# Gate logits of a graph-and-experts kernel: four tiles transposed at once, products three and six strips later, gate reading PSUM

## The chip, the cores and the metric

One Trainium2 chip, one of its NeuronCores. The metric is the device time of one execution in microseconds (us); a median of several runs is given. Lines are those of the kernel's source as the profile names them (L1235 is line 1235). PE is the matrix engine (TensorE), DVE the vector engine, ACT the scalar engine, POOL GpSimd, SP the engine that only issues DMAs here.

## The reference

The input is `x` (3125 nodes, 256 features) and 103125 edges. A graph layer runs twice over the same edges (a hypergraph convolution, PReLU), and an expert layer follows:

```python
x = x + gnn(layernorm(x), W1, b1, W2, b2, prelu_a, edges)      # two convolutions
xf = layernorm(x)
probs = softmax(xf @ gate_w + gate_b)                          # 8 experts
top2_vals, top2_idx = top_k(probs, 2)
cw = zeros.at[node, top2_idx].add(top2_vals)
out = sum over experts e of cw[:, e] * (gelu(xf @ W1[e] + b1[e]) @ W2[e] + b2[e])
x = x + out
```

The change touches `xf @ gate_w + gate_b`, the gate's logits, and the order of the work around them.

## The kernel before

The nodes are 25 tiles of 128 rows (`NT`), and the hyperedges 25 strips of 125 (`NS`). The edges are turned into dense count matrices, so that each graph convolution is a set of matmuls. The stage that the change is in is the last of these, `tensor_second_product`: for each block of node tiles it sums over all 25 strips, with four f16 matmuls for a strip (L1170). The 25 tiles form seven blocks, `BLOCKS`: blocks 0 to 4 of four tiles (512 columns wide), block 5 of three (384) and block 6 of two (256). Ahead of each strip loop the block's counts are loaded by SP in two halves (strips 0 to 12, and the rest).

Between the strips of block `bi`, PE does work for earlier blocks, at places written out by hand (L1174 to L1179):

- after strip 2: `tensor_logits(bi - 2)` (L1213). It takes four tiles of finished, normed rows (`ybuf`), one after another: two transposes for a tile into PSUM (L1235), a copy into `ycol` by ACT (`scalar_columns`, L973; two slots), two logical products with the gate's weights, four instructions for a tile (L1221), and a copy of the 8 logits of each row out of PSUM into `logit_acc` by DVE (`vector_logits`, L1768). The transposes of a tile wait for the DVE copy of the tile two before, as both use bank 6 or 7.
- after strip 4: `tensor_weights(bi - 1)`, four f32 matmuls for a tile (L1210), 16 for a full block.
- after strip 17: `tensor_ranks(bi - 2)`, two small products (L1250, L1251) that count how many rows chose each expert.

The other engines have orders of their own, which `vector_program`, `scalar_program` and `pool_program` write out. For each `bi`, DVE does `vector_logits` and `vector_gate` of group `bi - 2` (L1783 to L1827: softmax, choice of two experts, with one exponential by ACT at L978), then `vector_second_layer(bi - 1)` (L1680 to L1718: bias, PReLU, residual, layer norm; its last instruction makes the `ybuf` rows that the next block's logits take), then `vector_places(bi - 2)` (L1840 to L1863: the row numbers to send to). The first five instructions of the places (L1840, L1842) read the ranks out of PSUM and raise `s_ranks_out`. In block 5 `vector_dispatch` follows (L1875 to L1905). In the first blocks the addition to `xt` inside the second layer is done by POOL (`pool_finish`, L726), and DVE waits for it ahead of its statistics (L1706). Block 6 does the addition on DVE.

POOL, for each `bi` up to 5: `pool_parts` (L733, four loads of expert weights), `pool_finish(bi - 1)` (L726, L729), `pool_send(bi - 2)` (L743, eight indirect DMAs that store four tiles of rows at the places that their experts read). ACT, for each `bi`: columns, exponential, the residual's rows (L940), the norm's root (L945), the f16 halves of the rows (L952), then the block's two copies out of PSUM (`scalar_block`, L931).

Behind the strips come 56 expert tiles (`tensor_experts`). SP gathers their rows (`sync_gather`, L653). It may start when the first half of block 6 is summed and the sends of tiles 0 to 15 have landed; behind four gathers SP issues the last part of the experts' bias rows (L578), once block 6 is summed. The first expert tile's bias addition on DVE (L2029) waits for that part.

Of the kernel before, what the change touches and what calls it, by code (L numbers as in the profile page):

```python
# [6 lines left out]
ACT = mybir.ActivationFunctionType  # L7
# [6 lines left out]
P = 128  # L14
# [22 lines left out]
def gnn_moe_kernel(nc, x, src, dst, gW1, gb1, gW2, gb2, prelu_a, gate_w, gate_b, W1, b1, W2, b2, out):  # L37
    N, D = x.shape
    E = src.shape[0]
    NE, _, H = W1.shape  # L40
    NT = -(-N // P)
    TAIL = N - (NT - 1) * P
    NG = N // GROUP
    NS = NG // STRIP_GROUPS
# [3 lines left out]
    FB = D // P  # L48
# [30 lines left out]
    with ExitStack() as ctx:  # L79
# [3 lines left out]
        def sig(name):  # L83
            return ctx.enter_context(nc.semaphore(name))
# [34 lines left out]
        ident_f = sb("ident_f", [P, P], F32)  # L119
# [209 lines left out]

        s_ynorm, s_u, s_x_added, s_var2, s_std2 = [sig(n) for n in ("residual_rows", "layer_rows", "x_added", "variances_2", "deviations_2")]  # L330
        s_y, s_y_high, s_y_rest = sig("y_rows"), sig("y_high"), sig("y_rest")
        s_y_turned, s_ycol, s_logits, s_logits_out = sig("y_turned"), sig("y_copied"), sig("logits_summed"), sig("logits_copied")
# [19 lines left out]
        NB = len(BLOCKS)  # L352
# [6 lines left out]
        FIRST_HALF_AT = 16  # L359
        SENDS_AT = {6: (16, 17), 7: (17, 18), 8: (18, 19), 9: (19, 20), 15: (20, 22), 16: (22, 24), 17: (24, 25)}  # L360
        TWICE = 2
        BACK_FROM = FTILES + A_TILES + 5
        IN_LOOP = (ETILES + 2 - BACK_FROM) // 2

# [601 lines left out]
                e.activation(ycol[:, a % 2, :], ps[:, 7, a % 2 * D:(a % 2 + 1) * D], ACT.Copy).then_inc(s_ycol, 1)  # L966

        def scalar_columns(e, bi):
            for a in range(*TILES[bi]):
                e.wait_ge(s_y_turned, a + 1)  # L970
                if a >= 2:
                    e.wait_ge(s_logits, a - 1)
                e.activation(ycol[:, a % 2, :], ps[:, 6 + a % 2, 0:D], ACT.Copy).then_inc(s_ycol, 1)  # L973

        def scalar_gate(e, bi):
            bn = GATES[bi][1]
# [180 lines left out]
        def tensor_second_product(e):  # L1157
            e.wait_ge(s_rest, 2 * NS)
            for bi, (b0, bn) in enumerate(BLOCKS):
                n = NB + bi  # L1160
                w = bn * P
                if bi >= 2:
                    e.wait_ge(s_p2_out, 2 * (bi - 1))
                for hi, (s0, s1) in enumerate(HALVES):
                    h = n * 2 + hi
                    e.wait_ge(s_block[h % 3], 16 * (h // 3 + 1))
                    for s in range(s0, s1):
                        for fb in range(FB):
                            for part in range(2):
                                ins = e.matmul(ps[:, 2 * (n % 2) + fb, 0:w], ef[0:SROWS, s, part * LOW + fb * P:part * LOW + (fb + 1) * P],  # L1170
                                               block_slot(h)[0:SROWS, s - s0, 0:w], start=s == 0 and part == 0, stop=s == NS - 1 and part == 1)
                                if fb == FB - 1 and part == 1 and s == s1 - 1:
                                    ins.then_inc(s_p2, 1)
                        if s == 2 and bi >= 2:  # L1174
                            tensor_logits(e, bi - 2)
                        if s == 4 and bi >= 1:
                            tensor_weights(e, bi - 1)
                        if s == 17 and bi >= 2:
                            tensor_ranks(e, bi - 2)  # L1179

        def y_tile(a):
# [31 lines left out]
        def tensor_logits(e, bi):  # L1213
            b0, b1_ = TILES[bi]

            def product(a):
                e.wait_ge(s_ycol, a + 1)
                if a == 0:
                    e.wait_ge(s_gate_scaled, 1)
                for fb in range(FB):  # L1220
                    ins = e.matmul(ps[:, 6 + a % 2, D:D + NE], ycol[:, a % 2, fb * P:(fb + 1) * P], gatew[:, fb, :], start=fb == 0, stop=fb == FB - 1)  # L1221
                ins.then_inc(s_logits, 1)

            if bi >= 1:
                e.wait_ge(s_ranks_out, bi)
            for a in range(b0, b1_):
                if a - 2 >= b0:
                    product(a - 2)
                e.wait_ge(s_y, a + 1)
                if a >= 2:  # L1230
                    e.wait_ge(s_logits_out, a - 1)
                else:
                    e.wait_ge(s_rest, 2 * NS)
                for fb in range(FB):
                    ins = e.transpose(ps[:, 6 + a % 2, fb * P:(fb + 1) * P], ybuf[:, a % 4, fb * P:(fb + 1) * P], ident_f[:, :])  # L1235
                ins.then_inc(s_y_turned, 1)
            for a in range(max(b0, b1_ - 2), b1_):
                product(a)

        def rank_bank(g):  # L1240
            return 6 + g % 2 if g < NGATE - 2 else 7

        def tensor_ranks(e, g):
            b0, bn = GATES[g]
            bank, n = rank_bank(g), bn * NE
            ph = pick_h[:, 0:bn, :].rearrange("p a k -> p (a k)")
            e.wait_ge(s_picked, g + 1)
            if g < NGATE - 1:
                e.wait_ge(s_logits_out, b0 + bn)
            e.matmul(ps[:, bank, 256:256 + n], tri_h[:, :], ph, start=True, stop=True)  # L1250
            e.matmul(ps[:, bank, 320:320 + n], ones_sq[:, :], ph, start=True, stop=True).then_inc(s_ranked, 1)  # L1251

# [102 lines left out]
        def vector_program(e):  # L1355
# [114 lines left out]
                vector_both_rest(e, s, v, settle)  # L1470
            for bi in range(NB):
                if bi >= 2:
                    vector_logits(e, bi - 2, v)
# [287 lines left out]
            for _ in vector_dispatch_rest(e, v, settle):  # L1761
                yield

        def vector_logits(e, bi, v):
            b0, b1_ = TILES[bi]
            for a in range(b0, b1_):
                e.wait_ge(s_logits, a + 1)
                e.tensor_copy(logit_acc[:, a - b0, :], ps[:, 6 + a % 2, D:D + NE]).then_inc(s_logits_out, 1)  # L1768

        def vector_gate(e, bi, v, settle):  # L1770
            b0, bn = GATES[bi]
            shp3, shp4 = [P, bn, NE], [P, bn, NE, NE]
# [1 line left out]
            ca, cb = cmp_a[:, 0:bn], cmp_b[:, 0:bn]  # L1774
            per_node = rd[:, 0:bn].rearrange("p (a o) -> p a o", o=1).broadcast_to(shp3)
            low = lower[:, :, :].rearrange("p (o k) n -> p o k n", o=1).broadcast_to(shp4)
            if bi < NGATE - 1:
                e.wait_ge(s_logits_out, b0 + bn)
                logits = logit_acc[:, 0:bn, :]
            else:  # L1780
                e.wait_ge(s_logits, NT)
                logits = ps[:, 5, 0:bn * NE].rearrange("p (a k) -> p a k", k=NE)
            e.tensor_tensor(p3, logits, gatebr[:, :].rearrange("p (o k) -> p o k", o=1).broadcast_to(shp3), ALU.add).then_inc(vstep, v.one())  # L1783
            settle()
            e.tensor_reduce(rd[:, 0:bn], p3, AX.X, ALU.max).then_inc(vstep, v.one())
# [330 lines left out]
```

## Time and profile before

| what | value |
|---|---|
| median of 3 runs | 1033.16 us (1032.57 to 1036.2) |
| the profiled execution, its own time | 1034.11 us |
| its span from first to last instruction | 1032.3 us |
| PE busy | 956.0 us (93%) |
| DVE busy | 627.4 us (61%) |
| ACT busy | 428.4 us (41%) |
| POOL busy | 187.6 us (18%) |
| mean granted TensorE clock | 0.969 |

Times in the rows further down are us from the span's start, lengths of one instruction are ns only where it says so. A row of a timeline gives start, length from the first start to the last end, engine, line, operation and tiles, and how many instructions are merged; brackets give the idle time of the engine ahead of it and what ended it. PEclk is the granted clock of TensorE in that stretch: 1.00 is 2.4 GHz, 0.50 is 1.2 GHz. The ends of matmuls are modelled.

### The profile page before, as it was taken

The numbers are of one execution on the slowest core, as the hardware profiler recorded it, in microseconds if no ns is written. First come the engines' busy times: TensorE is split into PE (matmuls) and PEld (weight loads), VectorE is DVE, ScalarE is ACT, GpSimd is POOL, SyncE is SP. The second block draws the span as 40 slices with busy tenths as digits, with TensorE's granted clock in tenths as the row PEclk, the third lists the DMA queues.
The fourth block names the chain that finished last, engine by engine and source line by source line (L and its number), as shares of the span: only waits on it lengthen the run. The fifth ranks groups of instructions, "written<-read, shape, count | busy, mean of one in ns | idle before, by whom it ended". The sixth has DMA issues, their size and how long they took to land.

```text
span 1032.3 us, 21062 instructions
## 1 busy us (share of the span) xinstructions
PE 956.0 (93%) x7666; PEld 692.6 (67%) x7666; DVE 627.4 (61%) x1672; ACT 428.4 (41%) x774; POOL 187.6 (18%) x230
## 2 busy tenths in 40 slices
PE   4788999999998999999999999999998899899991
PEld 1567989898987888886444445455566676577771
DVE  8876878778784354465111110467667678866785
ACT  5575878878675011111000001213233474455552
POOL 2200000000000011111000000335554044633321
PEclk9899999999999999999999999999998999999996
DMA  8553565656634687776444473626552422242555
GB/s 278 193 214 133 189 232 207 224 211 214 243 153 165 209 277 274 268 243 236 154 159 157 140 256 128 209 82 231 189 188 73 155 91 90 84 116 79 176 164 180
DMA packets 101807, 187.40 MB, mean 182 GB/s; under 512 B 7358, under 2 KB 78526, under 8 KB 101446
## 3 DMA queue, kind: packets, MB, share of 16 engines
q1 hardware_dynamic: 82598, 134.00, 37.6%
q0 software_dynamic: 15584, 48.56, 13.6%
q10 hardware_dynamic: 3520, 3.42, 1.1%
q8 instruction: 67, 1.10, 0.4%
q14 instruction: 38, 0.31, 0.1%
HBM read 109.07 MB, written 76.88 MB: 180 GB/s over the span
## 4 chain that ended last, share of the span: by engine, by line
PE 81%; DVE 11%; DMA 3%; issue 2%; ACT 1%; SPq 0%; POOL 0%; DVEq 0%; ACTq 0%; POOLq 0%
PE ps L1151 14%; PE ps L1086 13%; PE ps L1123 12%; PE ps L1170 12%; PE ps L1318 7%; PE ps L1298 6%; PE ps L1053 6%; PE ps L1117 3%; PE ps L1210 2%; PE ps L1308 2%; PE ps L997 2%; DVE blocks L1442 2%; DVE blocks L1440 2%; PE ps L1287 1%; DMA xt<-x 1%
## 5 line engine op out<-in xcount | busy, mean ns | idle before, releaser
L1123 PE MATMUL ps<-region 128*128 128x257 f16 x1250 | 165.2, 273 | 0.0
L1151 PE MATMUL ps<-ef,blocks 125*128 125x257 f16 x1250 | 141.8, 276 | 3.8 <-issue 3.8
L1170 PE MATMUL ps<-blocks,ef 125*128 125x512 f16 (+2 forms) x700 | 142.9, 366 | 1.6 <-DVE ef L1625 1.6
L1151 PEld LDWEIGHTS ps<-ef,blocks 125*128 125x128 f16 x1250 | 123.1, 99 | 22.5 <-issue 4.1
L1086 PE MATMUL ps<-region 128*128 128x512 f16 x625 | 135.9, 379 | 1.1 <-DVE ef L1625 1.1
L1123 PEld LDWEIGHTS ps<-region 128*128 128x128 f16 x1250 | 115.1, 98 | 12.1
L779 ACT ACTIVATE region<-ps 128x500 f16<-128x500 f32 (+1 forms) x175 | 95.6, 546 | 63.0 <-PE ps L1053 59.3
L1170 PEld LDWEIGHTS ps<-blocks,ef 125*128 125x128 f16 x700 | 69.4, 100 | 69.5 <-issue 4.1
L1086 PEld LDWEIGHTS ps<-region 128*128 128x128 f16 x625 | 60.9, 98 | 75.7 <-issue 1.6
L1442 DVE TENSOR_TENSOR blocks<-edge_cols,iota_h 128x1024 f16<-128x1024 f16 (+1 forms) x175 | 109.6, 626 | 0.0
L1053 PE MATMUL ps<-blocks 128*128 128x125 f16 x1250 | 101.3, 220 | 8.5 <-DVE blocks L1442 6.2
L1440 DVE TENSOR_TENSOR blocks<-edge_cols,region 128x1000 f16<-128x1000 f16 (+1 forms) x175 | 107.7, 615 | 0.0
L1053 PEld LDWEIGHTS ps<-blocks 128*128 128x128 f16 x1250 | 84.7, 98 | 20.7 <-DVE blocks L1442 15.4
L1318 PE MATMUL ps<-region,blocks 128*128 x672 | 85.2, 276 | 5.4 <-DVE ef L2044 5.1
L917 ACT ACTIVATE region<-ps 128x896 f16<-128x896 f16 (+1 forms) x100 | 83.2, 832 | 3.1 <-PE ps L1117 3.0
L1298 PE MATMUL ps<-region,blocks 128*128 x336 | 82.3, 381 | 2.3 <-ACT blocks L959 1.1
L714 POOL DMA_INDIRECT rows_of_picks<-ef,blocks x56 | 54.3, 970 | 139.6 <-DVE ef L2044 138.4
L1622 DVE SCALAR_TENSOR_TENSOR work<-ps,binv,ef 125x256 f32<-125x256 f32 x25 | 12.1, 483 | 108.7 <-ACT ef L808 108.7
L1318 PEld LDWEIGHTS ps<-region,blocks 128*128 128x128 f16 x672 | 65.1, 98 | 16.6 <-issue 7.5
L803 ACT ACTIVATE region<-stage,sW 128x1024 f16<-128x1024 f32 x16 | 18.3, 1148 | 127.8 <-DMA stage<-L_ffn_W 124.7
L959 ACT ACTIVATE blocks<-ps 128x512 f16<-128x512 f16 x56 | 33.4, 597 | 90.4 <-PE ps L1287 90.3
L808 ACT ACTIVATE ef<-ps,binv 125x256 f16<-125x256 f32 x25 | 11.8, 474 | 124.1 <-PE ps L1086 124.0
(302 smaller groups left out, 1223.9 us busy)
## 6 DMA issues: line engine op xcount, KB each, us to landing
ounts_src_side_then_rows<-region SPq DMA_DIRECT2D x25, 800.0 KB, 4.6
counts_dst_side<-region SPq DMA_DIRECT2D x25, 800.0 KB, 3.4
region<-ounts_src_side_then_rows SPq DMA_DIRECT2D x25, 800.0 KB, 4.3
blocks<-counts_dst_side SPq DMA_DIRECT2D x10, 1664.0 KB, 10.3
stage<-L_ffn_W POOLq DMA_DIRECT2D x32, 512.0 KB, 5.4
blocks<-counts_dst_side SPq DMA_DIRECT2D x10, 1536.0 KB, 6.5
weights_split<-region POOLq DMA_DIRECT2D x16, 512.0 KB, 5.2
region<-weights_split POOLq DMA_DIRECT2D x16, 512.0 KB, 6.0
```

The lines of the kernel that those rows point to most:

```text
L714: e.indirect_dma_start(out=picked_dram, out_offset=bass.IndirectOffsetOnAxis(ap=to_row[:, t % 8:t % 8 + 1], axis=0), in_=yo[:, t % 4, :], ...
L779: e.activation(side[:, s % 2, :, q0 * GROUP:(q0 + qn) * GROUP].rearrange("p a (g j) -> p a g j", j=GROUP), ps[:, QUAD_BANKS[n % 3], 0:qn * ...
L917: e.activation(strips[:, 2 + s % 2, a0 * P:(a0 + an) * P], bank_h(2 + k % 2)[:, 0:an * P], ACT.Copy).then_inc(s_turned_out, 1)
L1053: ins = e.matmul(ps[:, bank, k * GC:(k + 1) * GC], ohQ[:, n % OH_RING, k, :, r], ohA[:, n % OH_RING, k, 0:GC, r], start=r == 0, stop=r == 1)
L1086: ins = e.matmul(ps[:, 6 + s_ % 2, 0:2 * D], side[:, s_ % 4, a, :], feat[:, a, 0:2 * D], start=a == 0, stop=a == NT - 1)
L1123: ins = e.matmul(ps[:, 4 + s % 2, 0:n], counts[:, a, :], feat[:, a, at:at + n], start=a == 0 and at == 0, stop=a == NT - 1 and at == LOW, ...
L1151: ins = e.matmul(ps[:, node_bank(b0 + k), 0:n], block_slot(h)[0:SROWS, s - s0, k * P:(k + 1) * P], ef[0:SROWS, s, at:at + n], start=s == 0 ...
L1170: ins = e.matmul(ps[:, 2 * (n % 2) + fb, 0:w], ef[0:SROWS, s, part * LOW + fb * P:part * LOW + (fb + 1) * P], block_slot(h)[0:SROWS, s - s ...
L1298: ins = e.matmul(ps[:, b, :], xcol[:, b, (xp * FB + fb) * P:(xp * FB + fb + 1) * P], region[:, bass.ds(offset[t] + (wp * FB + fb) * H, H)] ...
L1318: ins = e.matmul(result_slot(t), hcol[:, b, hp, hb * P:(hb + 1) * P], region[:, bass.ds(offset[t] + 2 * FB * H + (wp * HB + hb) * D, D)], ...
L1440: e.tensor_tensor(ohA[:, ring, 0:qn, 0:GC, :], codeT[:, g0:g0 + qn, :].rearrange("p g (o r) -> p g o r", o=1).broadcast_to([P, qn, GC, 2]) ...
L1442: e.tensor_tensor(ohQ[:, ring, 0:qn, :, :], placeT[:, g0:g0 + qn, :].rearrange("p g (o r) -> p g o r", o=1).broadcast_to([P, qn, P, 2]), i ...
```

## The change

PE's `tensor_logits` is split. `tensor_turns` transposes all four tiles after strip 2, into banks 6 and 7 side by side; it waits for all four rows of `ybuf` and for the ranks of the group before. `tensor_logits` now holds the products of two tiles; it is called after strips 5 and 8 in blocks 2 to 4, and after strips 3 and 4 in blocks 5 and 6 (in strip 4, ahead of the weights' product). All logits of a group land side by side in bank 6, and the gate's first instruction reads them from there, so the 20 DVE copies and their semaphore go. The ranks always use bank 7; in block 6 they are formed after strip 24 in place of 17. ACT's copies are the same 20, and the last of each group wait for products of the first two tiles.

```diff
+        LOGITS_AT = [(5, 8) if bi < NB - 2 else (3, 4) for bi in range(NB)]
...
         def scalar_columns(e, bi):
-            for a in range(*TILES[bi]):
-                e.wait_ge(s_y_turned, a + 1)
+            b0, bn = GATES[bi]
+            for k in range(bn):
+                a = b0 + k
+                e.wait_ge(s_y_turned, a + 1 if k % 2 else a + 2)
                 if a >= 2:
                     e.wait_ge(s_logits, a - 1)
-                e.activation(ycol[:, a % 2, :], ps[:, 6 + a % 2, 0:D], ACT.Copy).then_inc(s_ycol, 1)
+                e.activation(ycol[:, a % 2, :], turned_tile(k), ACT.Copy).then_inc(s_ycol, 1)
...
                         if s == 2 and bi >= 2:
-                            tensor_logits(e, bi - 2)
+                            tensor_turns(e, bi - 2)
+                        if bi >= 2 and s in LOGITS_AT[bi]:
+                            tensor_logits(e, bi - 2, LOGITS_AT[bi].index(s))
                         if s == 4 and bi >= 1:
                             tensor_weights(e, bi - 1)
-                        if s == 17 and bi >= 2:
+                        if s == (17 if bi < NB - 1 else NS - 1) and bi >= 2:
                             tensor_ranks(e, bi - 2)
...
+        def tensor_turns(e, g):
+            b0, bn = GATES[g]
+            e.wait_ge(s_y, b0 + bn)
+            if g >= 1:
+                e.wait_ge(s_ranks_out, g)
+            else:
+                e.wait_ge(s_rest, 2 * NS)
+            for k in range(bn):
                 for fb in range(FB):
+                    ins = e.transpose(turned_tile(k)[:, fb * P:(fb + 1) * P], ybuf[:, (b0 + k) % 4, fb * P:(fb + 1) * P], ident_f[:, :])
+                ins.then_inc(s_y_turned, 1)
+
+        def turned_tile(k):
+            return ps[:, 6 + k // 2, k % 2 * D:(k % 2 + 1) * D]
+
+        def tensor_logits(e, g, half):
+            b0 = GATES[g][0]
+            if g == 0 and half == 0:
+                e.wait_ge(s_gate_scaled, 1)
+            e.wait_ge(s_ycol, b0 + 2 * half + 2)
+            for k in (2 * half, 2 * half + 1):
+                a = b0 + k
+                for fb in range(FB):
+                    ins = e.matmul(ps[:, 6, k * NE:(k + 1) * NE], ycol[:, a % 2, fb * P:(fb + 1) * P], gatew[:, fb, :], start=fb == 0, stop=fb == FB - 1)
                 ins.then_inc(s_logits, 1)
...
         def rank_bank(g):
-            return 6 + g % 2 if g < NGATE - 2 else 7
+            return 7
...
-        def vector_logits(e, bi, v):
-            b0, b1_ = TILES[bi]
-            for a in range(b0, b1_):
-                e.wait_ge(s_logits, a + 1)
-                e.tensor_copy(logit_acc[:, a - b0, :], ps[:, 6 + a % 2, D:D + NE]).then_inc(s_logits_out, 1)
...
-            if bi < NGATE - 1:
-                e.wait_ge(s_logits_out, b0 + bn)
-                logits = logit_acc[:, 0:bn, :]
-            else:
-                e.wait_ge(s_logits, NT)
-                logits = ps[:, 5, 0:bn * NE].rearrange("p (a k) -> p a k", k=NE)
+            e.wait_ge(s_logits, b0 + bn)
+            logits = ps[:, 6 if bi < NGATE - 1 else 5, 0:bn * NE].rearrange("p (a k) -> p a k", k=NE)
```

## Rows read from the trace of the kernel before

**Rows 1.** The page's chain that ended last, by engine.

```profile
PE 81%; DVE 11%; DMA 3%; issue 2%; ACT 1%; SPq 0%; POOL 0%; DVEq 0%; ACTq 0%; POOLq 0%
```

**Rows 2.** Timeline of PE, blocks 2 to 4: start, length, engine, line, tiles, count.

```profile
663.88 0.60 PE L1235 MATMUL ps<-ident_f,ybuf 128*128 128x128 f32 x4
...
696.28 0.60 PE L1235 MATMUL ps<-ident_f,ybuf 128*128 128x128 f32 x4
...
727.33 0.60 PE L1235 MATMUL ps<-ident_f,ybuf 128*128 128x128 f32 x4
```

**Rows 3.** The chain in order of time, blocks 1 to 3: start, length, piece.

```profile
640.72 3.46 PE ps L1210 x16
...
700.09 0.61 PE ps L1221 x4
...
707.58 11.22 PE ps L1170 x52
```

**Rows 4.** Windows of one engine table: stretch, length, busy by engine, PEclk, DMA.

```profile
613.04:614.70 1.66, 0.05 (x2) 0.05 (x2) 0.97 (x2) 0.47 (x1) 0.00 (x0) 1.00 0.00 0
614.70:618.20 3.50, 3.50 (x17) 1.61 (x18) 0.00 (x0) 0.00 (x0) 0.00 (x0) 1.00 0.00 0
700.60:703.30 2.70, 2.70 (x10) 1.13 (x11) 2.03 (x9) 2.42 (x6) 2.24 (x3) 0.62 0.73 280
890.30:892.35 2.05, 0.04 (x2) 0.04 (x1) 1.95 (x10) 0.77 (x2) 1.44 (x3) 1.00 0.22 80
892.35:895.80 3.45, 3.45 (x15) 2.14 (x16) 3.04 (x10) 0.63 (x1) 3.09 (x2) 0.51 0.16 36
```

**Rows 5.** Timeline of DVE in block 5: gate, second layer, places, dispatch.

```profile
762.40 0.19 DVE L1783 TENSOR_TENSOR pr<-logit_acc,gatebr 128x32 f32<-128x32 f32 x1
...
767.88 1.65 DVE L1680 SCALAR_TENSOR_TENSOR work<-ps,dinv,gb2row 128x256 f32<-128x256 f32 x4
...
777.88 1.76 DVE L1718 TENSOR_SCALAR ybuf<-xt,mv,rstd 128x256 f32<-128x256 f32 x4
...
780.35 0.19 DVE L1842 TENSOR_TENSOR place<-ps,runs 128x32 f32<-128x32 f32 x1
...
787.27 0.19 DVE L1905 SCALAR_TENSOR_TENSOR row_u<-blocks 128x25 uint32<-128x25 f32 x1
```

**Rows 6.** Timeline of PE in blocks 5 and 6.

```profile
757.74 0.60 PE L1235 MATMUL ps<-ident_f,ybuf 128*128 128x128 f32 x4
...
768.45 8.62 PE L1170 MATMUL ps<-blocks,ef 125*128 125x384 f16 x52
...
782.81 0.60 PE L1235 MATMUL ps<-ident_f,ybuf 128*128 128x128 f32 x4
...
797.49 5.84 PE L1170 MATMUL ps<-blocks,ef 125*128 125x256 f16 x52
```

**Rows 7.** Timeline of POOL in block 5 (column order as above).

```profile
765.25 2.20 POOL L733 DMA_DIRECT2D region<-weights_split  x4
772.97 3.25 POOL L726 TENSOR_TENSOR xt<-xt,work 128x256 f32<-128x256 f32 x4 [5.52 <-DVE work L1695]
...
784.80 1.03 POOL L743 DMA_INDIRECT ounts_src_side_then_rows<-edge_cols,node_row_u  x1 [3.38 <-DVE node_row_u L1863]
...
793.85 1.22 POOL L743 DMA_INDIRECT ounts_src_side_then_rows<-edge_cols,node_row_u  x1 [0.30 <-issue]
```

**Rows 8.** The sends of line 743: time from issue to landing.

```profile
DMA to landing us min/median/max: 2.4/2.7/6.7
```

**Rows 9.** Timeline of SP's queue at the start of the experts.

```profile
802.63 3.65 SPq L653 DMA_DIRECT2D blocks<-ounts_src_side_then_rows  x4
806.47 0.34 SPq L578 DMA_DIRECT2D ef<-L_ffn_b  x1
```

**Rows 10.** The page's DMA issues: the last part of the expert biases.

```profile
ef<-L_ffn_b SPq DMA_DIRECT2D x1, 512.0 KB, 4.9
```

**Rows 11.** Timeline of DVE: the first expert tile's bias.

```profile
811.93 0.75 DVE L2029 SCALAR_TENSOR_TENSOR ef<-ps,iW,ef 128x512 f32<-128x512 f32 x1 [3.38 <-PE ps L1298]
```

More of the change, by code:

```diff
@@ L331, in gnn_moe_kernel @@
         s_y, s_y_high, s_y_rest = sig("y_rows"), sig("y_high"), sig("y_rest")
-        s_y_turned, s_ycol, s_logits, s_logits_out = sig("y_turned"), sig("y_copied"), sig("logits_summed"), sig("logits_copied")
+        s_y_turned, s_ycol, s_logits = sig("y_turned"), sig("y_copied"), sig("logits_summed")
         s_shifted, s_exp, s_picked = sig("logits_shifted"), sig("exponentials"), sig("experts_picked")
@@ L1211, in tensor_weights @@
                 ins.then_inc(s_wprod, 1)
-        def tensor_logits(e, bi):
-            b0, b1_ = TILES[bi]
[L1216 to L1219, printed above, removed]
-                for fb in range(FB):
-                    ins = e.matmul(ps[:, 6 + a % 2, D:D + NE], ycol[:, a % 2, fb * P:(fb + 1) * P], gatew[:, fb, :], start=fb == 0, stop=fb == FB - 1)
-                ins.then_inc(s_logits, 1)
-            if bi >= 1:
-                e.wait_ge(s_ranks_out, bi)
-            for a in range(b0, b1_):
[L1227 to L1231, printed above, removed]
-                else:
[L1233 to L1238, printed above, removed]
+        def tensor_turns(e, g):
[6 more added lines that the diff above has]
+            for k in range(bn):
+                for fb in range(FB):
+                    ins = e.transpose(turned_tile(k)[:, fb * P:(fb + 1) * P], ybuf[:, (b0 + k) % 4, fb * P:(fb + 1) * P], ident_f[:, :])
[11 more added lines that the diff above has]
+                    ins = e.matmul(ps[:, 6, k * NE:(k + 1) * NE], ycol[:, a % 2, fb * P:(fb + 1) * P], gatew[:, fb, :], start=fb == 0, stop=fb == FB - 1)
+                ins.then_inc(s_logits, 1)
         def rank_bank(g):
-            return 6 + g % 2 if g < NGATE - 2 else 7
+            return 7
         def tensor_ranks(e, g):
@@ L1247, in tensor_ranks @@
             e.wait_ge(s_picked, g + 1)
-            if g < NGATE - 1:
-                e.wait_ge(s_logits_out, b0 + bn)
             e.matmul(ps[:, bank, 256:256 + n], tri_h[:, :], ph, start=True, stop=True)
@@ L1472, in vector_program @@
                 if bi >= 2:
-                    vector_logits(e, bi - 2, v)
                     for _ in vector_gate(e, bi - 2, v, settle):
@@ L1762, in vector_tail @@
                 yield
-        def vector_logits(e, bi, v):
-            b0, b1_ = TILES[bi]
-            for a in range(b0, b1_):
-                e.wait_ge(s_logits, a + 1)
-                e.tensor_copy(logit_acc[:, a - b0, :], ps[:, 6 + a % 2, D:D + NE]).then_inc(s_logits_out, 1)
         def vector_gate(e, bi, v, settle):
@@ L1776, in vector_gate @@
             low = lower[:, :, :].rearrange("p (o k) n -> p o k n", o=1).broadcast_to(shp4)
-            if bi < NGATE - 1:
-                e.wait_ge(s_logits_out, b0 + bn)
-                logits = logit_acc[:, 0:bn, :]
-            else:
-                e.wait_ge(s_logits, NT)
-                logits = ps[:, 5, 0:bn * NE].rearrange("p (a k) -> p a k", k=NE)
+            e.wait_ge(s_logits, b0 + bn)
+            logits = ps[:, 6 if bi < NGATE - 1 else 5, 0:bn * NE].rearrange("p (a k) -> p a k", k=NE)
             e.tensor_tensor(p3, logits, gatebr[:, :].rearrange("p (o k) -> p o k", o=1).broadcast_to(shp3), ALU.add).then_inc(vstep, v.one())
```

## The prediction

> **What bounds the kernel now.** I read the page's chain first: 81% of it is PE [rows 1], so in most of the kernel what PE waits for or does is the time. I then went through PE's timeline in the stretch that the change edits, where the block period stands out: the logits of blocks 2, 3 and 4 start at 663.88, 696.28 and 727.33 us, 32.40 and 31.05 apart [rows 2]. The chain in order of time gives the bricks of such a period: 13 strips take 11.22 us (0.863 a strip), a full block's weights product 3.46 us, four products of logits 0.61 us [rows 3]; four transposes take 0.60 us [rows 2]. The logits stage of block 3 lasts from 696.28 to 700.70, 4.42 us [rows 2, 3], though eight transposes (1.0 us pipelined) and sixteen products (2.4) are only 3.4. Period 31.05 = 25 strips 21.57 + weights 3.46 + logits 4.42 + 1.60 unexplained. The windows explain it: straight behind the logits the granted clock is 0.62 over 2.7 us [rows 4], PE at 1.2 GHz for a while after a stretch of tiny instructions and waits. So the stage costs 1.0 us of waits and 1.6 us of slow clock in each block, more in block 2 (period 1.35 longer).
>
> DVE is not the bound there, but its work after the logits is a fixed train [rows 5]: from the gate's first instruction (762.40) to the second layer's first (767.88) 5.5 us, from there to the last `ybuf` row (777.88+1.76=779.64) 11.8 us, to `s_ranks_out` (780.35+0.19=780.54) another 0.9. That train is the heart of the prediction.
>
> **The change, part by part.**
>
> *PE alone in blocks 2 to 4.* Transposes 1.0, strips 21.57, weights 3.46, products 2.4, ranks 0.1: 28.5 us a period, 2.5 less than 31.05. The copies by ACT (0.4 us each) lie beside three strips and the weights product, so no product waits. The removed DVE copies and the gate's read of PSUM count nothing: reading the ranks from PSUM at the same size takes 0.19 us and so does the gate's first add from SBUF [rows 5]; if it were slower, it is one instruction of that size a block.
>
> *What is late next.* The last product now ends behind 1.0 + six strips 5.2 + weights 3.5 + 2.4 = 12.1 us, not 4.4, and only then does DVE's train begin. The next transposes wait for all of it, ranks included: 12.0+5.5+11.8+0.9 = 30.2 us from transposes to transposes. PE is there after 28.5, so it stands idle 1.7 us at each strip 2. Starts: block 3 at 663.9+30.2 = 694.1 (2.2 earlier than before), block 4 at 724.3 (3.0), block 5 at 754.5, against 757.74 [rows 6]: 3.2 us gained. Queued behind the waiting transposes are all remaining strips. ACT's `scalar_block` also comes after its rows' halves, 0.5 us behind DVE's rows, still ahead of the weights product that needs it.
>
> *Block 5.* A strip is 8.62/13 = 0.66 us [rows 6], the products come after strips 3 and 4: last product 1.0+1.3+2.4 = 4.7 after the start, as before. Gate at 759.2, second layer at 764.7. Its POOL step (L726) begins 5.1 us later [rows 5, 7], wanted at 769.8. But POOL has the sends of the group before: they start 5.2 us after the rows are made [rows 5, 7], that is 753.6+5.2 = 758.8, take 10.3 us (784.80 to 795.07 in rows 7) and the weight loads 2.2: POOL is free at 771.3. Before it had idled 5.52 us there [rows 7]. So 1.5 us is lost to POOL, a queue the change does not touch: rows at 764.7+11.8+1.5 = 778.0, ranks and block 6's transposes at 778.9, against 782.81 (3.9 earlier). PE arrives there around 777. Dispatch ends 7.8 us behind the rows as before [rows 5], and the old 3.4 us in which the next group's transposes stood behind it goes: products need no DVE now.
>
> *Block 6 and the start of the experts.* PE needs 1.0 + 22 strips of 0.45 [rows 6] + 2.4 + 2.6 = 15.9 us, done at 794.8, when half of its strips now have not even begun (the 52 matmuls from 797.49 are 13 of them, rows 6). That is not what counts. SP's first gather wants the sends of group 3: first send 778.0+5.2 = 783.2 (was 784.80), last ends 793.5, landed 2.7 later [rows 8] at 796.2; with 0.9 for SP's own issue [rows 9] the gather starts at 797.1, against 802.63. Four gathers and the bias part follow 3.84 behind [rows 9], landing 4.9 later [rows 10]: the first bias addition at 797.1+8.8 = 805.9, against 811.93 [rows 11]. DVE is at the latest there at 785.8 + 5.5 + 11.8 + 1.0 = 804.1, in time. The ranks after strip 24 are in time too. **Sum without clock: 6.0 us.** From there the expert tiles run as before.
>
> *The clock.* The waits of 1.7 us with transposes behind are new. Nearest rows disagree [rows 4]: PE idle from 613.04 to 614.70 left PEclk at 1.00 in what followed; idle 890.30 to 892.35 after small transposes was followed by 0.51 over 3.45 us. One drop costs what it costs now, 1.6 us, or nothing. Idle 1.7 plus 1.0 of transposes lies between the rows; of the two waits (blocks 3, 4) I take one drop, 1.6 us, as a coin tossed twice. Around block 5's transposes PE waits 2.3 us (its strips are shorter) and then has tiny products close together; I take a drop, but the train hides most: 0.3 us. The page "TensorE: Matmul & The Clock Gate" of the Trainium skill says in Part 4 (PE-mode transpose) that transposes do not count as busy time of the engine as other matmuls do and do not bring it to its full clock; by that both waits would drop, and the gain would be 2.5 us. This trace has no stretch of transposes alone to test it on.
>
> **Sum:** 6.0-1.6-0.3 = 4.1 us. The profiled execution took 1034.11, 0.95 over the median of 1033.16; it becomes 1030.0, the median 1029.1. I say **1029.0**.
>
> **The rivals.**
>
> *A. No new drop in blocks 3 and 4:* gain 5.7 to 6.3, time 1027.1. For: 613 to 615. Against: 890 to 892, and that the clock fell behind the old stage too [rows 4], which was busier than an idle wait.
>
> *B. DVE's train is no bound,* PE's 28.5 us rules: gain 3.9+2.5+2.5 by block 5, then the sends again, 9 to 10 us in all, time 1023.5. Against: every link of the train is a wait in the code with a measured length. I see no slack in it.
>
> *C. Hidden anyway:* the start of the experts is held by something that I have not placed (SP's queue, the bias load under other traffic, a late gather), or two full drops and a longer POOL delay; gain 0 to 2, time 1032. For: three of the last four links are not PE.
>
> *D. Slower: a wait at strip 2 costs more clock than the old stage.* If PE falls to 1.2 GHz at each wait and stays there for twice the usual time, as the excess of block 2 (1.35 us on top of 1.6) shows it can, the fall runs through the weights product and both groups of products, which the train now waits for: 3.0 us in each of blocks 3 and 4 and 2.5 in block 5, in place of the 1.6 that each block pays now off the train. 6.0-8.5 = -2.5, time 1035.7. It decides once the three together cost over 6.0, 2.0 each.
>
> *E. It doesn't do what it says:* the products do not run free of ACT, because the copies of tiles 2 and 3 wait on the products of 0 and 1. After strip 3 that leaves 0.66 us for 0.8 of copy and latency: 0.2 us in blocks 5 and 6, nothing in 2 to 4. Held within the range, no case of its own.
>
> **How the numbers follow.** Forecast (gain 2.5 to 5.5) 0.47; A 0.27; B 0.05; C 0.14; D 0.07. From 1025.2 (part of B left out) to 1032.6 (C without its end, D left out) holds a little over 8 in 10. A measurement can tell about 0.5%, 5.2 us. Faster by more: all of A and B and 0.06 of the forecast, 0.38. Slower by more: most of D, 0.05. The rest, 0.57, lies within.
>
> **What would show it.** Right: in the chain of waits, new lines "PE L(transposes) waits for DVE L1842" of 1.5 to 2.5 us, three or four of them; transposes at about 694, 724.5, 754.5 (a drop moves the next by 1.6); POOL's L726 in block 5 waiting for nothing; the first gather within 1.5 us of the last send's landing, in place of following the sum of block 6. The rows after a wait show PEclk 0.50 in about half the cases. Wrong: no wait at strip 2 (B); the first gather unchanged beside earlier sends (C); two low stretches in each block (D); a gate's first add well over 0.19 us.

## The result and the profile after

The changed kernel takes 1026.11 us (median of 4 runs, 1024.32 to 1028.7), the kernel before 1033.95 in the same comparison (4 runs, 1032.57 to 1036.2). The ratio is 0.9927, with a 95% interval of 0.9912 to 0.9943: 0.7% faster. In a later comparison, of five runs of it and fifteen of the kernel before, it was again 0.9927 (0.9913 to 0.9941). The time is inside the range given, and 2.9 us under the predicted one. The forecast gave its highest chance, 0.57, to a change of less than 0.5% (5.2 us); the result, 7.8 us, lies beyond that. Of all executions reported here one ran in a slower state, an execution of early_all with 1034.24 us at a mean granted clock of 0.933, and its ratio leaves that one out.

The profiled execution of the changed kernel took 1028.7 us, the longest of its four runs, with a span of 1026.8. A good part of that is from ahead of the change: block 2's transposes begin at 665.18, in the kernel before at 663.88 [rows 2], though nothing before them differs, and in the twelve profiles below they begin anywhere from 662.11 to 665.10. So I measure each profile from the transposes of block 2 to the end of its span: 1032.28-663.88 = 368.40 us before, 1026.84-665.18 = 361.66 after, a gain of 6.7 us that the start does not blur.

The timeline of PE after (start, length, engine, line, shapes, count, idle time before and what ended it; L1228 are the transposes, L1243 the products), which answers to [rows 2, 3, 6]:

```profile
665.18 1.04 PE L1228 MATMUL ps<-ident_f,ybuf 128*128 128x128 f32 x8
...
694.71 1.07 PE L1228 MATMUL ps<-ident_f,ybuf 128*128 128x128 f32 x8 [1.78 <-DVE place L1835]
...
705.06 0.96 PE L1243 MATMUL ps<-gatew,ycol 128*128 128x8 f32 x8
...
724.35 1.06 PE L1228 MATMUL ps<-ident_f,ybuf 128*128 128x128 f32 x8 [1.86 <-DVE place L1835]
...
753.98 1.84 PE L1228 MATMUL ps<-ident_f,ybuf 128*128 128x128 f32 x8 [2.49 <-DVE place L1835]
...
758.68 1.06 PE L1243 MATMUL ps<-gatew,ycol 128*128 128x8 f32 x8
...
778.84 1.07 PE L1228 MATMUL ps<-ident_f,ybuf 128*128 128x128 f32 x8 [1.17 <-DVE place L1835]
...
794.13 0.18 PE L1254 MATMUL ps<-pick_h,tri_h 128*128 128x32 f16 x1
...
800.27 0.59 PE L1291 MATMUL ps<-ident_h,blocks 128*128 128x128 f16 x4 [5.93 <-DMA blocks<-ounts_src_side_then_rows]
800.64 3.73 PE L1215 MATMUL ps<-gw2T,stT 128*128 128x256 f32 x8
```

The reader is to see three things. The block period is 29.53, 29.64 and 29.63 us in place of 32.40 and 31.05. And each start from block 3 on has a wait for L1835, the addition that raises `s_ranks_out`: 1.78, 1.86, 2.49 and 1.17 us. The waits that were removed came to 1.0 us in a block, for ACT's and DVE's copies; this one is new, and stands for all that DVE does after the last product. At the end PE is idle for 5.93 us ahead of the first expert rows, where the kernel before had 1.87 and strips from 797.49 on [rows 6]; the weights product behind it takes 3.73 us.

The timeline of DVE in block 3, which answers to [rows 5]:

```profile
706.06 0.19 DVE L1776 TENSOR_TENSOR pr<-ps,gatebr 128x32 f32<-128x32 f32 x1 [8.11 <-PE ps L1243]
...
711.54 1.66 DVE L1683 SCALAR_TENSOR_TENSOR work<-ps,dinv,gb2row 128x256 f32<-128x256 f32 x4
...
721.55 1.76 DVE L1721 TENSOR_SCALAR ybuf<-xt,mv,rstd 128x256 f32<-128x256 f32 x4
...
724.02 0.19 DVE L1835 TENSOR_TENSOR place<-ps,runs 128x32 f32<-128x32 f32 x1
```

From the gate's first instruction to the second layer 5.48 us, to the last row of `ybuf` 11.77, to the ranks 0.90: the same lengths as before, now hung behind the product at 705.06+0.96. The gate's first add reads PSUM and takes 0.19 us, as it did from SBUF [rows 5].

Windows of the changed kernel (stretch, length, busy of PE, PE's loads, DVE, ACT, POOL, then PEclk and DMA): the waits of blocks 3 and 5 and that for the first expert rows, each with what follows, as [rows 4].

```profile
692.90:694.70 1.80, 0.03 (x1) 0.02 (x1) 1.63 (x8) 1.52 (x5) 1.80 (x3) 1.00 1.08 383
694.70:698.20 3.50, 3.49 (x20) 2.54 (x21) 2.90 (x18) 1.04 (x3) 0.75 (x2) 1.00 0.59 210
751.50:754.00 2.50, 0.02 (x1) 0.05 (x1) 2.33 (x10) 2.09 (x6) 1.88 (x3) 1.00 0.99 299
754.00:757.40 3.40, 3.40 (x16) 2.83 (x16) 2.87 (x18) 1.02 (x3) 0.72 (x2) 0.52 0.01 2
794.40:800.20 5.80, 0.00 (x0) 0.00 (x0) 5.20 (x20) 1.81 (x5) 0.00 (x0) 0.85 0.38 136
800.20:804.20 4.00, 3.93 (x13) 3.06 (x14) 0.74 (x4) 0.60 (x1) 0.00 (x0) 0.50 0.68 215
```

After 1.8 us of idle time PEclk stays at 1.00, after 2.5 us it is 0.52, and after 5.8 us 0.50. The last is where the experts begin.

POOL and SP at that start, as [rows 7, 9], a line of the chain of waits, and the first bias addition, as [rows 11]:

```profile
771.22 3.15 POOL L727 TENSOR_TENSOR xt<-xt,work 128x256 f32<-128x256 f32 x4
...
792.10 0.97 POOL L744 DMA_INDIRECT ounts_src_side_then_rows<-edge_cols,node_row_u  x1 [0.30 <-issue]
```

```profile
789.09 0.34 SPq L572 DMA_DIRECT2D ef<-L_ffn_b  x1
797.95 3.65 SPq L654 DMA_DIRECT2D blocks<-ounts_src_side_then_rows  x4
801.64 0.43 SPq L579 DMA_DIRECT2D ef<-L_ffn_b  x1
```

```profile
792.10 4.99 DMA ounts_src_side_then_rows<-edge_cols,node_row_u
```

```profile
806.35 0.75 DVE L2022 SCALAR_TENSOR_TENSOR ef<-ps,iW,ef 128x512 f32<-128x512 f32 x1 [4.72 <-PE ps L1302]
```

POOL's addition (L727) now has no idle time ahead of it, where it had 5.52 us [rows 7]: POOL is the late one. The last send is issued at 792.10 and lands 4.99 us later; the first gather starts 0.9 us behind that, at 797.95, and no longer with the sum of block 6, whose ranks PE formed at 794.13. The load at 789.09 is the first part of the expert biases, 1.5 MB. SP issues it once the first half of block 6 is summed; that now comes ahead of the last sends, where before the change it came behind them (801.18).

### The profile page after: what moved, and what is told of

It is laid out like the page before. It is cut to its first block, busy times and chain, and to the rows that moved or that the text cites. A ratio compares the mean times of both kernels' runs of the same rounds, so it can differ in the third digit from the quotient of the medians.

```text
span 1026.8 us, 21022 instructions
## 1 busy us (share of the span) xinstructions
PE 947.1 (92%) x7666; PEld 687.8 (67%) x7666; DVE 625.0 (61%) x1652; ACT 427.8 (42%) x774; POOL 188.0 (18%) x230
## 4 chain that ended last, share of the span: by engine, by line
PE 76%; DVE 13%; POOL 3%; issue 3%; DMA 3%; ACT 1%; SPq 0%; DVEq 0%; ACTq 0%; POOLq 0%
PE ps L1154 14%; PE ps L1089 13%; PE ps L1126 12%; PE ps L1322 7%; PE ps L1302 7%; PE ps L1056 6%; PE ps L1173 6%; PE ps L1120 3%; PE ps L1000 2%; PE ps L1312 2%; DVE blocks L1446 2%; PE ps L1215 2%; DVE blocks L1444 2%; POOL ounts_src_side_then_rows L744 2%; POOL xt L727 1%
## 5 line engine op out<-in xcount | busy, mean ns | idle before, releaser
L1173 PE MATMUL ps<-blocks,ef 125*128 125x512 f16 (+2 forms) x700 | 139.2, 357 | 1.6 <-DVE ef L1628 1.6
L804 ACT ACTIVATE region<-stage,sW 128x1024 f16<-128x1024 f32 x16 | 18.3, 1148 | 130.2 <-DMA stage<-L_ffn_W 127.2
```

## The experiments

"From block 2" below is the measure defined above; of the changed kernel it is 361.7 and, in its second profile (after_again), 361.3.

| run | median us | from block 2 | gather of tile 0, from block 2 |
|---|---|---|---|
| before | 1033.5 to 1034.3 | 368.4 | 138.8 |
| the changed kernel | 1026.11, again 1026.82 | 361.7, 361.3 | 132.8, 132.8 |
| early_all | 1017.86, again 1017.88 | 351.5, 352.5 | 124.0, 124.0 |
| late_all | 1041.38 | 375.5 | 147.3 |
| b5_late | 1030.06 | 364.8 | 135.4 |
| at_once | 1025.15 | 360.1 | 130.4 |
| early_tail | 1017.03 | 352.7 | 123.9 |
| tail_warm | 1015.36 | 349.7 | 124.0 |
| parts_first | 1026.48 | 360.5 | 130.5 |
| one_copy | 1029.33 (one run), again 1031.77 | 365.4, 365.1 | 137.0, 137.2 |
| ranks_17 | 1028.44 (one run) | 361.8 | 132.8 |

**early_all: the products early in every block.** Is DVE's train the period?

```diff
-        LOGITS_AT = [(5, 8) if bi < NB - 2 else (3, 4) for bi in range(NB)]
+        LOGITS_AT = [(3, 4) for bi in range(NB)]
```

> Products after strips 3 and 4 in all blocks, not only in 5 and 6. Theory (the vector engine's train from the last product to the ranks sets the period of blocks 2 to 4, 29.6 us from transposes to transposes): the last product ends 4.4 us behind the transposes in place of 11.3, the train needs only 22.7, and PE's own 27.7 us becomes the period: no wait at strip 2, block 5 begins 5.6 us earlier against block 2, POOL is no longer late there (1 us more), in all 6 us under the changed kernel, about 1020. Rival (the clock): products this close together lose the granted clock as the old logits stage did, 1.6 us a block, and the period is 29.3: 1 to 2 us faster at most.

Measured: ratio 0.9838 (0.9821 to 0.9854), repeated 0.9843 (0.9830 to 0.9857). PE's timeline, and POOL's addition of block 5:

```profile
664.52 1.04 PE L1228 MATMUL ps<-ident_f,ybuf 128*128 128x128 f32 x8
...
692.19 1.04 PE L1228 MATMUL ps<-ident_f,ybuf 128*128 128x128 f32 x8
...
719.86 1.04 PE L1228 MATMUL ps<-ident_f,ybuf 128*128 128x128 f32 x8
...
746.89 1.04 PE L1228 MATMUL ps<-ident_f,ybuf 128*128 128x128 f32 x8
...
749.90 1.06 PE L1243 MATMUL ps<-gatew,ycol 128*128 128x8 f32 x8
...
769.28 1.07 PE L1228 MATMUL ps<-ident_f,ybuf 128*128 128x128 f32 x8 [0.40 <-DVE place L1835]
...
790.80 0.59 PE L1291 MATMUL ps<-ident_h,blocks 128*128 128x128 f16 x4 [6.01 <-DMA blocks<-ounts_src_side_then_rows]
```

```profile
761.57 3.25 POOL L727 TENSOR_TENSOR xt<-xt,work 128x256 f32<-128x256 f32 x4 [2.76 <-DVE work L1698]
```

Periods of 27.67, 27.67 and 27.03 us, no wait in blocks 3 to 5, 0.40 in block 6. The window of block 3's transposes and products shows the clock, and that of block 4 has the same 1.00:

```profile
692.20:697.00 4.80, 4.80 (x36) 3.96 (x35) 0.37 (x2) 2.71 (x5) 3.58 (x5) 1.00 1.08 390
```

PE is busy throughout and PEclk stays at 1.00: the rival falls, and the train is what the waits of the changed kernel come from. By block 5 the gain is 6.4 us where 5.6 were expected (82.4 in place of 88.8 from block 2), and the first gather comes 8.8 us earlier (132.8 to 124.0). In the median the kernel gains 8.3 us, where 6 were expected. The other 2.4 us lie in block 5. With the clock at 1.00 its last product ends 4.07 us behind its transposes (749.90+1.06-746.89), in the changed kernel 5.76 (758.68+1.06-753.98), 1.7 us more. And POOL, done with the sends early, now waits 2.76 us for the rows that it adds, where in the changed kernel the rows waited for POOL. There POOL would have been busy until 771.22 whatever the clock did, so both had to go together.

**late_all: three strips later.**

```diff
-        LOGITS_AT = [(5, 8) if bi < NB - 2 else (3, 4) for bi in range(NB)]
+        LOGITS_AT = [(8, 11) if bi < NB - 2 else (3, 4) for bi in range(NB)]
```

> Products after strips 8 and 11 in blocks 2 to 4 in place of 5 and 8. Theory (train): each period grows by three strips, 2.6 us, to 32.2, and the wait of the transposes from 1.8 to 4.4 us; 7.8 us slower than the changed kernel by block 5, about 1034, plus the clock lost to the longer waits. Rival (PE's own work is the period, the waits are an accident of one execution): no change, 1026.

Measured: 1041.38, ratio 1.0076 (1.0058 to 1.0095), some 15 us over the changed kernel, where the train alone gave 7.8. PE's timeline:

```profile
663.40 1.04 PE L1228 MATMUL ps<-ident_f,ybuf 128*128 128x128 f32 x8
...
695.51 1.94 PE L1228 MATMUL ps<-ident_f,ybuf 128*128 128x128 f32 x8 [4.36 <-DVE place L1835]
...
730.25 1.94 PE L1228 MATMUL ps<-ident_f,ybuf 128*128 128x128 f32 x8 [4.37 <-DVE place L1835]
...
764.69 1.94 PE L1228 MATMUL ps<-ident_f,ybuf 128*128 128x128 f32 x8 [5.01 <-DVE place L1835]
```

The first period is 32.11, as the train says (32.2). The next are 34.74 and 34.44: 2.3 to 2.6 more than the train, and the windows tell why.

```profile
691.20:695.50 4.30, 0.00 (x0) 0.02 (x1) 3.66 (x17) 2.36 (x7) 1.85 (x3) 0.82 0.89 316
695.50:700.50 5.00, 4.99 (x16) 3.02 (x17) 2.90 (x18) 1.05 (x3) 1.54 (x3) 0.50 0.00 0
```

With 4.3 us of idle time ahead, the whole stretch of transposes, strips and weights runs at 0.50, and these lie in the train when the products come after them. This is the cost that rival D described, and its sign: with products this late the kernel is 7.9 us slower than before the change (1033.53 in the same comparison).

**b5_late: block 5 alone.** The edit puts `NB - 1` in place of `NB - 2` in the same line.

> Block 5 alone has its products after strips 5 and 8, the other blocks as in the changed kernel. Theory (block 5's train sets the sends, and they set the first gather): the last product ends 4.4 us later, 1 of them hidden behind POOL, which was late there; the first gather and the end 3.5 us later, about 1029.6. Rival (the start of the experts hangs on something else, such as the expert bias rows or the sum of block 6): no change.

Measured: 1030.06, ratio 0.9969 (0.9956 to 0.9981); 3 to 4 us slower than the changed kernel and 3.1 to 3.5 from block 2, as expected; the wait at block 6's transposes grows from 1.17 to 6.59 us. So it is the train of block 5 that sets when the rows can be sent and the experts start. The gather itself is only 2.6 us later, because here the 1.5 MB of biases are issued at 797.45, behind the last send, as before the change. That send lands 2.44 us after its issue, and the gather behind the biases takes 5.21 us; in the changed kernel the two take 4.99 and 2.18. The order swaps which of them is slow.

**at_once: grouping without spacing.**

```diff
-        LOGITS_AT = [(5, 8) if bi < NB - 2 else (3, 4) for bi in range(NB)]
+        LOGITS_AT = [(2, 2) for bi in range(NB)]
...
                         if bi >= 2 and s in LOGITS_AT[bi]:
-                            tensor_logits(e, bi - 2, LOGITS_AT[bi].index(s))
+                            for half in range(2):
+                                tensor_logits(e, bi - 2, half)
```

> The four tiles are still transposed together, but all products follow at once after strip 2. Theory: the stage takes about 3.0 us with ACT's copies between, in place of 4.42 before the change; the train is no bound; the period is 28.5 us if the clock holds and 30.1 if it falls behind the stage. I expect the fall in most blocks, so 1024 to 1027, near the changed kernel: then grouping saves the waits and spacing saves the clock. Rival (spacing the products is worth nothing by itself, the grouping is the whole gain): clock 1.00 in blocks 3 and 4, 4 us faster than the changed kernel.

Measured: 1025.15, ratio 0.9914 (0.9897 to 0.9932), the same as the changed kernel or a little better. The windows behind the products of blocks 2, 3 and 4:

```profile
667.80:671.20 3.40, 3.40 (x10) 1.47 (x11) 2.45 (x10) 2.66 (x7) 0.00 (x0) 0.52 0.54 191
698.60:701.90 3.30, 3.30 (x10) 1.34 (x10) 2.63 (x10) 2.66 (x7) 2.69 (x5) 0.52 0.77 296
729.40:732.70 3.30, 3.30 (x10) 1.48 (x9) 2.73 (x11) 2.76 (x6) 2.77 (x4) 0.53 0.35 129
```

The clock falls behind the stage in every block, as it did before the change (windows just behind the stages of blocks 5 and 6 have 0.63 and 0.50). The stage is now 3.96 us (694.59 to 698.55) in place of 4.42, not 3.0, since each pair of products waits 0.3 to 0.5 us for ACT. Yet the time equals that of the changed kernel: it loses 2.5 us by block 5 and has them back where the sends start, because its train is short. So the spacing of the change, at 5 and 8, is worth nothing net: what it saves in clock it pays in the train.

**one_copy: the copy back.** One DVE copy of the 32 logits columns ahead of the gate:

```diff
+                    e.wait_ge(s_logits, b0 + bn)
+                    e.tensor_copy(logit_acc[:, 0:bn, :], ps[:, 6, 0:bn * NE].rearrange("p (a k) -> p a k", k=NE)).then_inc(vstep, v.one())
+                    settle()
...
-            logits = ps[:, 6 if bi < NGATE - 1 else 5, 0:bn * NE].rearrange("p (a k) -> p a k", k=NE)
+            logits = logit_acc[:, 0:bn, :] if bi < NGATE - 1 else ps[:, 5, 0:bn * NE].rearrange("p (a k) -> p a k", k=NE)
```

> The changed kernel with one copy of the 32 logits columns to SBUF put back ahead of the gate, which then reads SBUF. Theory (the copy lies in the train, the place read from is worth nothing): the gate's first add takes 0.19 us as before, the period of blocks 3 and 4 grows by the copy alone, from 29.6 to 29.9 us, 0.9 us in all. Rival (an add from PSUM costs more than one from SBUF): the add is shorter and the period grows by less.

> one_copy once more. Theory A (the wait of 2.0 us in place of 1.8 is enough to lose the clock each time): periods of blocks 3 and 4 again 31.5 us, and the median 3 to 4 us over after_again. Theory B (the falls were chance): periods of 29.8 to 29.9 in at least one of the two, and the median about 1 us over after_again.

The first period grows by the copy alone (29.76, again 29.75). The others, expected at 29.9, are 31.47 and 31.45, again 31.47 and 31.46. Windows of the second profile, the waits of blocks 3 and 4, each with what follows:

```profile
692.90:694.90 2.00, 0.05 (x1) 0.08 (x2) 1.83 (x8) 1.72 (x6) 1.91 (x3) 1.00 1.08 385
696.30:699.60 3.30, 3.30 (x10) 1.63 (x8) 1.57 (x14) 0.00 (x0) 0.56 (x1) 0.50 0.06 19
724.40:726.40 2.00, 0.08 (x1) 0.11 (x2) 1.83 (x8) 1.72 (x5) 1.95 (x4) 1.00 1.09 372
727.00:730.30 3.30, 3.30 (x11) 1.52 (x10) 2.24 (x17) 0.64 (x2) 0.06 (x1) 0.50 0.02 6
```

A wait of 2.0 us in place of 1.8, and the clock falls in both blocks of both profiles; each fall lengthens the period by 1.7 us. With the wait at 1.8 (after, after_again, b5_late, ranks_17, parts_first) it held in blocks 3 and 4 all ten times. The median of the second is 1031.77, 5 us over the changed kernel in the same comparison. Theory A holds in both profiles, and B's in neither. How often the clock fell in the executions that were not profiled is not shown: they spread from 1028.5 to 1033.2, but the profile of one_copy has both falls and took 1029.33. The gate's first add takes 0.19 us from SBUF too, so the place that it reads from is worth nothing, while the copy lengthens a period by 0.23 us. From block 2 the copies cost 3.5 to 4.1 us in all, most of it through the clock.

**after_again, early_again:** the controls.

> The changed kernel once more, for its spread and for the clock. Theory: the waits of 1.8 us at strip 2 of blocks 3 and 4 leave the clock at 1.00, as in the five profiles with that wait so far; the wait of 2.5 us in block 5 may lose it. What differs between executions is how early block 2 begins (662.1 to 665.2 us so far). Median 1025.5 to 1027.5. Rival (a fall there is a coin in each execution): at least one of the two falls.

> early_all once more, on the chip of the other three: 1016.5 to 1019, 8 to 9 us under after_again.

Both held: 1026.82 and 1017.88. In after_again the periods are 29.54, 29.64 and 29.63, and only block 5's wait of 2.49 us is followed by the slow clock.

**parts_first: POOL's weight loads ahead of everything.**

```diff
+            for i in range(4):
+                pool_parts(e, i)
             for bi in range(NB - 1):
-                if bi >= 2:
-                    pool_parts(e, bi - 2)
```

> The changed kernel with POOL's 16 loads of expert weights all issued ahead of block 1's rows, none between sends. Theory: POOL's addition of block 5 (line 727) no longer stands behind the sends and the loads, which ended 1.0 us after the rows wanted it; block 6 begins and the first gather comes 0.9 us earlier, about 1025.2. Rival: 8 MB of loads at once delay the loads of the count blocks, and PE waits for a block in block 1 or 2: slower.

In the profile block 6 begins 22.54 us behind block 5, in place of 24.86, and the gather comes 2.3 us earlier from block 2, where 0.9 were expected; 0.8 to 1.2 us are left at the end. The clock has its part in that. The windows of block 5, its wait and what follows:

```profile
749.70:752.20 2.50, 0.08 (x1) 0.03 (x1) 2.33 (x10) 2.08 (x6) 1.87 (x3) 1.00 1.02 302
752.20:755.60 3.40, 3.40 (x28) 2.81 (x28) 2.88 (x18) 2.19 (x6) 0.74 (x2) 1.00 0.01 3
```

The wait is 2.42 us, almost the 2.49 of the changed kernel, and this time PEclk stays at 1.00. So the length of the wait alone does not decide; that copy's 2.0 us lost it four times and this 2.42 did not. With the clock at 1.00 the last product of block 5 is 1.7 us earlier, as in early_all, and this counts only because POOL is out of the way; of the 2.3 us POOL alone has some 0.7, what is left of the stretch from the gate to block 6's transposes. The medians show nothing (1026.48 against 1026.11 and 1026.82, where 1025.2 was expected). POOL was late by the profile, but what it is worth in time stays below what these runs resolve.

**ranks_17: the ranks of block 6 back after strip 17.**

> The changed kernel with the ranks of block 6 back after strip 17. Theory: the choice of experts is ready 1.4 us before PE reaches strip 17 of block 6, so nothing waits, and PE stands idle at the end of that block in any case: the first gather and the time are the same within noise. Rival: PE waits at strip 17, and the sum of block 6 ends later, which still costs nothing while the sends are the later ones.

361.8 from block 2, gather at the same place: in the one profile taken, that part of the change is worth nothing, as expected.

**early_tail and tail_warm: the start of the experts.** On top of early_all, first:

```diff
-            turn_rows(0)
             tensor_weights(e, NB - 1)
+            turn_rows(0)
...
+                    if bi == NB - 1:
+                        scalar_block(e, bi)
                     scalar_deviations_2(e, bi - 1)
...
+            e.wait_ge(s_p2, 4 * NB)
+            e.dma_start(b1rows[:, early * H:], b1_along[early * H:].partition_broadcast(P)).then_inc(s_b1_rows, 16)
             e.wait_ge(s_row_ids, 1)
```

(the wait and the load are taken out behind the four gathers), and then, between the two calls on PE:

```diff
+            e.wait_ge(s_parts, 16 * 2 * NE)
+            for i in range(14):
+                e.matmul(ps[:, 0, :], ident_h[:, :], region[:, i * 512:(i + 1) * 512], start=True, stop=True)
```

> early_all with three moves at the start of the experts: PE does the last block's weights product (8 instructions) while it waits for the first rows, not behind them; ACT copies block 6 out of PSUM before it waits for the norm of block 5; SP issues the last part of the expert bias rows before the sends are waited for. Theory (6.0 us of idle PE wait for the sends, then the weights product at half clock, 3.5 us, and the bias rows, all behind the first gather): the sends stay where they are, the first gather too; the first bias addition comes 1.6 us earlier if the first hidden product runs at 1.2 GHz, 2.9 us if at 2.4; median 1015 to 1016.5. Rival (the bias rows issued earlier only slow the gathers, or the vector engine is late): no change from early_all.

> early_tail with 14 f16 matmuls of 512 columns, whose result nobody reads, put into PE's idle stretch between the last block's weights product and the first expert rows (nothing else is changed; their bank is free). Theory (the idle stretch costs the clock, and that is where early_tail's gain went: 6.8 us at 1.2 GHz from the first rows on): PEclk stays at 1.00, the first hidden product takes 1.5 us in place of 2.7, the second tile's bias addition comes 2 us earlier against block 6's transposes, and the median is 1.5 to 2.5 us under early_again. Rival (the experts' start is bound by transfers or by ACT and DVE): no change.

early_tail: 1017.03, ratio 0.9837 (0.9813 to 0.9861), no different from early_all and above the 1015 to 1016.5 expected, although the first bias addition came 1.0 to 1.1 us earlier against block 6. tail_warm: 1015.36, ratio 0.9818 (0.9804 to 0.9831), 2.5 us under early_again on the same chip. PE's timeline of early_tail and of tail_warm (L1305 is the hidden product, L1334 the 14 filling matmuls):

```profile
783.62 1.97 PE L1218 MATMUL ps<-gw2T,stT 128*128 128x256 f32 x8 [0.75 <-issue]
788.96 0.61 PE L1294 MATMUL ps<-ident_h,blocks 128*128 128x128 f16 x4 [3.38 <-DMA blocks<-ounts_src_side_then_rows]
790.34 2.74 PE L1305 MATMUL ps<-region,blocks 128*128 x6 [0.78 <-ACT blocks L963]
...
794.28 2.17 PE L1305 MATMUL ps<-region,blocks 128*128 x6
```

```profile
785.07 1.97 PE L1218 MATMUL ps<-gw2T,stT 128*128 128x256 f32 x8 [0.75 <-issue]
786.87 3.19 PE L1334 MATMUL ps<-region,ident_h 128*128 128x512 f16 x14
790.14 0.40 PE L1294 MATMUL ps<-ident_h,blocks 128*128 128x128 f16 x4
791.31 1.47 PE L1305 MATMUL ps<-region,blocks 128*128 x6 [0.77 <-ACT blocks L963]
...
793.77 1.47 PE L1305 MATMUL ps<-region,blocks 128*128 x6 [0.33 <-ACT blocks L963]
```

The hidden products take 2.74 and 2.17 us behind an idle stretch of 3.4 us, and 1.47 and 1.47 behind one filled with matmuls that nobody reads. The filling, with the wait for the weights that it reads, is the only difference between the two; from block 2 it is worth 3.1 us (352.7 to 349.7). So the clock that PE loses while idle costs time here. Where early_tail's gain went can be read too. In early_all the weights product ran in the slow stretch (3.52 us) and the hidden products behind it took 1.46 and 1.47; in early_tail the hidden products themselves are in it. The second tile's bias addition came 29.3 and 29.2 us behind block 6's transposes in the two profiles of early_all and 29.2 in early_tail, so nothing was left of the gain there; in tail_warm it came after 26.6.

## Why the prediction was right or wrong

**What bounds it, and the train.** Right, and the runs hold it from three sides: products earlier, no wait and period 27.7; later, period 32.1; unchanged lengths of DVE's steps. The size was off: the terms gave 12.0 us from transposes to the end of the last product, it is 11.3. I priced eight products at 1.2 us, they take 0.82 before PE goes on, as they run into the strips behind them. With 0.6 us a period off, block 5 starts 88.8 us behind block 2, not 90.6. The same term makes PE's own period 27.7 us in early_all, not 28.5.

**The clock in blocks 3 and 4.** This step failed. I took one fall of 1.6 us out of two waits; neither profile of the changed kernel has one. The result is rival A in this, which had 0.27. From the page "TensorE: Matmul & The Clock Gate" of the Trainium skill (Part 4), by which transposes do not count as busy time of the engine as other matmuls do, I had drawn that both waits fall; in this trace the clock held at 1.00 through 1.8 us of idle time and the eight transposes behind it. That refutes what I drew from the page; whether transposes count is not shown by any run here. But it was a near thing: with 0.2 us more of waiting it fell in the four waits profiled. The two rows that I had [rows 4] go with these by their lengths, 1.66 us held and 2.05 us fell; the 2.42 us of parts_first that held do not, and what decides beside the length no run here settles.

**Block 5, POOL and the sends.** Right in kind: the wait at block 6 is 1.17 us, and the gather hangs on the sends. The sizes missed in both directions, and that the sum came out near is in part luck. Everything there was 1.8 us earlier than I had it, from the shorter train. The fall of the clock, priced at 0.3 us, put the last product at 5.76 us in place of 4.7 (4.07 with the clock at 1.00). It did not count in the end, but POOL hid it, not the train: POOL began at 771.22, 0.8 us behind the time at which the rows wanted it (from the gate to block 6's transposes 19.1 us, in early_all 18.3), where I had 1.5, and at full clock it would have been later by 1.7 more. And the last send took 4.99 us from its issue to landing. I had taken the median of 2.7 [rows 8], and counted it from the end of the issue, though that row counts from its start. In the eleven profiles in which the 1.5 MB of expert biases were issued ahead of the last send, by 1.9 to 3.2 us, it took 4.99 to 5.82 us; where they were issued behind it, it took 2.7 (before) and 2.44 (b5_late, at_once). In the changed kernel the five sends of that group ahead of the load landed in 2.5 to 2.8 us, the three behind it in 6.9, 5.7 and 5.0. The change itself brings that load forward. No run moved it alone, so that the load slows the send is argued from these profiles and not shown.

**The start of the experts.** A step is missing. I wrote that PE's early end in block 6 is not what counts, and did not ask what 5.9 us of idle time do to the clock of what follows. The weights product of the last block took 3.73 us in place of 1.95, and it stands between the first rows and the first hidden product. tail_warm shows that such a cost is real, 3.1 us from block 2 on top of early_tail; on the changed kernel itself the filling was not tried. I expected the bias rows to be the last to land; in the changed kernel it was this product.

**The sum.** Against block 2, the first bias addition came 811.93-663.88 = 148.05 us behind before, and 806.35-665.18 = 141.17 after: 6.9 us gained, 6.0 in my sum without the clock, 4.1 with it. Of the 2.8 us between, 1.9 are the clock terms that cost nothing in the end. The tail from there is the same to 0.2 us. The gain of the medians, 7.8 and 7.2 us, agrees with that within the scatter of the runs.

**Rival D**, a wait that costs more through the clock than the old stage did, came true in late_all, at 4.3 us of waiting. **Rival B** became true as soon as the products came early.

## What to carry to other kernels

When work is moved later on a busy engine to get rid of a wait, follow the other engine's work that hangs on it all the way round to the next use: here the products left PE's way and entered DVE's, and the best place was the earliest one at which nobody waited (after strips 3 and 4), not the one that left PE the smoothest. Measure from an event shortly ahead of the change, when the time of the start varies by 3 us from run to run. And price an idle stretch twice, once as it is and once as what runs behind it at half the clock.

## What the runs showed of the hardware that I had not expected

- An idle time of 1.8 us followed by 1.0 us of transposes left the granted clock at 1.00 ten times in ten, 2.0 us in none of four, and yet 2.42 us did once (parts_first); a stage of transposes and tiny products with only 0.84 to 0.93 us of idle time in it was followed by 0.50 to 0.63 in each block of at_once. The fall shows behind the stretch, on the work that waited.
- Matmuls whose result is not read, in a stretch that would be idle, made the ones behind them run at 2.4 GHz: 1.47 in place of 2.74 us.
- The issue of an indirect store cost POOL mostly 0.97 us (1.79 at most) and 0.30 to the next; its landing varied from 2.4 to 6.9 us, and the last one decides when the gather may start. That one landed in 2.44 to 2.7 us where the 1.5 MB load was issued behind it, and in 4.99 or more where the load was issued ahead of it.
